# A one-hot product on TensorE for the first expert's rows, a one-hot product for the last expert's return, and a reordered router stage, in a vision tower kernel

### What does this kernel compute?

```python
def moe(x_flat, w_g, c_fc, c_proj_e):
    logits = x_flat @ w_g.T
    top_vals, top_idx = jax.lax.top_k(logits, TOP_K)
    ...
    probs = jax.nn.softmax(masked, axis=-1)
    cap = get_capacity(n_tok)
    flat_e = top_idx.reshape(-1)
    onehot = jax.nn.one_hot(flat_e, N_EXP, dtype=jnp.int32)
    pos = jnp.cumsum(onehot, axis=0) - onehot
    slot = jnp.take_along_axis(pos, flat_e[:, None], axis=1)[:, 0]
    valid = slot < cap
    ...
    dispatched = jnp.einsum('tec,td->ecd', sec, x_flat)
    h = jax.nn.gelu(jnp.einsum('ecd,edh->ech', dispatched, c_fc), approximate=False)
    out = jnp.einsum('ech,ehd->ecd', h, c_proj_e)
    return jnp.einsum('tec,ecd->td', cb, out)
```

### What was edited?

The last layer norm is split: tiles 0 to 3 are normalised, transposed and multiplied by the router weights ahead of tiles 4 and 5. The rank product uses six matmuls with wider operands in place of 21. Spin matmuls (results unused) stand ahead of the last attention product (4) and of the rank product (7). VectorE builds a one-hot of tokens by slots for expert 0 (`oh0`), and TensorE multiplies it with `xn` (`d0`), which gives expert 0's rows already transposed; its two gathers are left out. The one-hot tiles for `ix` are built in three parts. The experts run in the order fc0, pj0, rows of 1, fc1, rows of 2 and 3, pj1, then in pairs, and at the end fc6, pj6, fc7, pj7. Expert 6's results are scattered to a buffer of their own, `y6d`; expert 7's are brought back by a one-hot product (`cb`) and not scattered. The rows of experts 0 to 5 are read back and added while expert 7 is worked on.

```diff
+        y6b = big4[0:TT, NS * D:NS * D + NT * D].rearrange("p (t d) -> p t d", t=NT)
+        tokens7 = vB[0:CT, :]
+        oh0 = big2[0:TT, 6 * CAP:12 * CAP].rearrange("p (t c) -> p t c", t=NT)
+        oh7 = h1T[0:CT, :, :]
...
-        for e in range(0, ME, 2):
-            ring.add([(("xt", e + s, c), "v") for s in range(2) for c in range(2)]
-                     + [(("fc", e + s, z), "s") for s in range(2) for z in range(4)]
-                     + [(("pj", e + s, c), "v") for s in range(2) for c in range(2)])
+        ring.add([("mr", "v"), ("cs", "v"), (("d0", 0), "s"), (("d0", 1), "s"), ("ix", "v")])
+        ORDER = [("fc", 0), ("pj", 0), ("xt", 1), ("fc", 1), ("xt", 2), ("xt", 3), ("pj", 1)]
+        for e in (2, 4):
+            ORDER += [("fc", e), ("fc", e + 1), ("xt", e + 2), ("xt", e + 3), ("pj", e), ("pj", e + 1)]
+        ORDER += [("fc", 6), ("pj", 6), ("fc", 7), ("pj", 7)]
+        for what, e in ORDER:
+            ring.add([(("fc", e, z), "s") for z in range(4)] if what == "fc" else [((what, e, c), "v") for c in range(2)])
+        ring.add([(("cb", t), "v") for t in range(NT)])
...
+            sp.dma_start(tokens(y6d), zero[:, 0:NT, :]).then_inc(yd_z, 16)
...
-            sp.wait_ge(sca, 16 * NS)
+            sp.wait_ge(sca, 16 * (NS - 4))
...
+            sp.wait_ge(sca6, 32)
             for u in range(2):
                 ts = slice(3 * u, 3 * u + 3)
-                sp.wait_ge(hh, u + 1)
+                sp.dma_start(y6b[:, ts, :], tokens(y6d)[:, ts, :]).then_inc(y6_in[u], 16)
+            for u in range(2):
+                ts = slice(3 * u, 3 * u + 3)
+                sp.wait_ge(hh, 3 * u + 3)
...
-            projected(B - 1)
-
-            tr_pairs("ln4", xn, 4 * NT)
-            te.wait_ge(*ring.done(("ln4", 2)))
-            ps = take("mr")
-            for t in range(NT):
-                mm = acc(ps[0:TT, t * 8:t * 8 + 8], [(xT[0:DH, k, t * TT:(t + 1) * TT], wg[:, k, :]) for k in range(2)])
+            projected(B - 1, 4)
+
+            def logits_of(ts):
+                for t in ts:
+                    te.wait_ge(*ring.done(("ln4", t // 2)))
+                    mm = acc(pm[0:TT, t * 8:t * 8 + 8], [(xT[0:DH, k, t * TT:(t + 1) * TT], wg[:, k, :]) for k in range(2)])
+                return mm
+            tr_pairs("ln4", xn, 4 * NT, groups=range(0, 2))
+            pm = psum[ring.bank("mr")]
+            te.wait_ge(*ring.free("mr"))
+            logits_of(range(0, 4))
+            tr_pairs("ln4", xn, 4 * NT, groups=range(2, 3))
+            logits_of(range(4, 6)).then_inc(bank_full, 1)
+            ps = take("cs")
+            spin(ps, 7)
+            te.wait_ge(sel_r, 1)
+            te.matmul(ps[0:TT, 0:48], tri[:, :], selb[:, :, :], start=True, stop=False)
+            for q in range(NT - 1):
+                mm = te.matmul(ps[0:TT, 8 * (q + 1):48].rearrange("p (t n) -> p t n", n=8), tones[:, :],
+                               selb[:, q, :].unsqueeze(1).to_broadcast([TT, NT - 1 - q, 8]), start=False, stop=q == NT - 2)
             mm.then_inc(bank_full, 1)
-            ps = take("cs")
-            te.wait_ge(sel_r, 1)
-            for t in range(NT):
-                mm = acc(ps[0:TT, t * 8:t * 8 + 8], [(tones[:, :], selb[:, q, :]) for q in range(t)] + [(tri[:, :], selb[:, t, :])])
+            ps = [take(("d0", k)) for k in range(2)]
+            for t in range(NT):
+                te.wait_ge(oh0_r, t + 1)
+                for k in range(2):
+                    mm = te.matmul(ps[k][0:DH, 0:CAP], xn[:, t, k * DH:(k + 1) * DH], oh0[:, t, :], start=t == 0, stop=t == NT - 1)
+                    if t == NT - 1:
+                        mm.then_inc(bank_full, 1)
+            ps = take("ix")
+            for z in range(2 * NT):
+                if z % 4 == 0:
+                    te.wait_ge(oh_r, z // 4 + 1)
+                mm = te.matmul(ps[0:CT, 0:3 * NS], ohj[:, z, :], ohi[:, z, :, :], start=z == 0, stop=z == 2 * NT - 1)
             mm.then_inc(bank_full, 1)
-            ps = take("ix")
-            te.wait_ge(oh_r, 1)
-            acc(ps[0:CT, 0:3 * NS], [(ohj[:, z, :], ohi[:, z, :, :]) for z in range(2 * NT)]).then_inc(bank_full, 1)
-            for e in range(0, ME, 2):
-                for s in range(2):
-                    for c in range(2):
-                        ps = take(("xt", e + s, c))
-                        te.wait_ge(gat[2 * (e + s) + c], 16)
-                        for k in range(2):
-                            mm = te.transpose(ps[0:DH, k * CT:(k + 1) * CT], xg[:, 2 * (e + s) + c, k * DH:(k + 1) * DH], ident[0:CT, 0:CT])
+
+            def gathered(e):
+                for c in range(2):
+                    ps = take(("xt", e, c))
+                    te.wait_ge(gat[2 * e + c], 16)
+                    for k in range(2):
+                        mm = te.transpose(ps[0:DH, k * CT:(k + 1) * CT], xg[:, 2 * e + c, k * DH:(k + 1) * DH], ident[0:CT, 0:CT])
+                    mm.then_inc(bank_full, 1)
+            def first(e):
+                s = e % 2
+                te.wait_ge(m_fc[s], 8 * (e - s) + 16)
+                te.wait_ge(*ring.done(("xt", e, 1) if e else ("d0", 1)))
+                fc = raw1[0:DH, s * 1536:(s + 1) * 1536].rearrange("p (k n) -> p k n", k=2)
+                for z, ms in enumerate(FC):
+                    ps = take(("fc", e, z))
+                    for q, m in enumerate(ms):
+                        mm = acc(ps[:, q * CAP:(q + 1) * CAP], [(fc[:, k, m * 128:(m + 1) * 128], xe[:, s, k, :]) for k in range(2)])
+                    mm.then_inc(bank_full, 1)
+
+            def second(e):
+                s = e % 2
+                te.wait_ge(m_pj[s], 8 * (e - s) + 16)
+                pj = raw2[:, s, :].rearrange("p (m n) -> p m n", m=6)
+                te.wait_ge(*ring.done(("fc", e, 3)))
+                for c in range(2):
+                    acc(take(("pj", e, c))[0:CT, 0:D],
+                        [(heT[:, s, m, c * CT:(c + 1) * CT], pj[:, m, :]) for m in range(6)]).then_inc(bank_full, 1)
+            for what, e in ORDER:
...
+            for what, e in ORDER:
+                if what == "fc":
+                    first(e)
+                elif what == "pj":
+                    second(e)
+                else:
+                    gathered(e)
+            te.wait_ge(oh7_r, 2)
+            ps = [take(("cb", t)) for t in range(NT)]
+            for c in range(2):
+                te.wait_ge(*ring.done(("pj", ME - 1, c)))
+                for t in range(NT):
+                    mm = te.matmul(ps[t][0:TT, 0:D], oh7[:, c, t * TT:(t + 1) * TT], yo[:, NS - 2 + c, :], start=c == 0, stop=c == 1)
+                    if c == 1:
                         mm.then_inc(bank_full, 1)
-                for s in range(2):
-                    te.wait_ge(m_fc[s], 8 * e + 16)
-                    te.wait_ge(*ring.done(("xt", e + s, 1)))
-                    fc = raw1[0:DH, s * 1536:(s + 1) * 1536].rearrange("p (k n) -> p k n", k=2)
-                    for z, ms in enumerate(FC):
-                        ps = take(("fc", e + s, z))
-                        for q, m in enumerate(ms):
-                            mm = acc(ps[:, q * CAP:(q + 1) * CAP], [(fc[:, k, m * 128:(m + 1) * 128], xe[:, s, k, :]) for k in range(2)])
-                        mm.then_inc(bank_full, 1)
-                for s in range(2):
-                    te.wait_ge(m_pj[s], 8 * e + 16)
-                    pj = raw2[:, s, :].rearrange("p (m n) -> p m n", m=6)
-                    te.wait_ge(*ring.done(("fc", e + s, 3)))
-                    for c in range(2):
-                        acc(take(("pj", e + s, c))[0:CT, 0:D],
-                            [(heT[:, s, m, c * CT:(c + 1) * CT], pj[:, m, :]) for m in range(6)]).then_inc(bank_full, 1)
...
+            ac.wait_ge(var_ready, 7)
+            ac.activation(rstd[:, 0:4], rstd[:, 0:4], ACT.Sqrt).then_inc(std_ready, 1)
             yb_out(B - 1)
-            ac.wait_ge(var_ready, 7)
-            ac.activation(rstd[:, 0:NT], rstd[:, 0:NT], ACT.Sqrt).then_inc(std_ready, 1)
-            evac_scaled("ln4", 1)
+            evac_scaled("ln4", 1, range(0, 2))
+            ac.wait_ge(var_ready, 8)
+            ac.activation(rstd[:, 4:6], rstd[:, 4:6], ACT.Sqrt).then_inc(std_ready, 1)
+            evac_scaled("ln4", 1, range(2, 3))
             ac.wait_ge(mlg, 1)
             ac.activation(pv[:, :, :], pv[:, :, :], ACT.Exp).then_inc(mexp, 1)
+            for k in range(2):
+                ps = full(("d0", k))
+                ac.activation(xe[:, 0, k, :], ps[0:DH, 0:CAP], ACT.Copy, scale=flnw[:, 1, k:k + 1]).then_inc(emptied_s, 1)
...
+            def row_variance(ts):
+                own()
+                for t in ts:
+                    st(ve.bn_aggr(mv[:, t, :], bn[:, t, :]))
+                own()
+                ve.tensor_scalar(rstd[:, ts.start:ts.stop], mv[:, ts.start:ts.stop, 1], EPS, None, ALU.add).then_inc(var_ready, 1)
+
+            def norm_rows(ts, n):
+                ve.wait_ge(std_ready, n)
```

(137 more changed lines are left out.)

### What does the profiler show before the change?

One profiled execution on the slowest core, in us unless ns is written; L12 is line 12 of the kernel. 1 busy time (PEld: TensorE's weight loads), 2 busy tenths in 40 slices (PEclk: granted clock), 3 DMA queues, 4 the chain that ended last, 5 costly groups with the idle time before them and its releaser, 6 DMA issues.

```text
span 604.7 us, 9208 instructions
## 1 busy us (share of the span) xinstructions
PE 532.7 (88%) x3549; PEld 468.2 (77%) x3549; DVE 242.6 (40%) x680; ACT 183.1 (30%) x341; POOL 83.9 (14%) x83
## 2 busy tenths in 40 slices
PE   6999979999989999999999978999999754799990
PEld 4777969667788999999999857876666453699990
DVE  1641753136566233333333489543433143122212
ACT  2132432222552534344342251412321321111120
POOL 0020000002000222212022001210000001762221
PEclk9877766958999799999999999999996655699996
DMA  8950000000000221222224110020000020265414
GB/s 291 232 154 1 2 1 0 1 0 2 0 1 2 78 73 38 93 92 98 98 98 117 39 41 1 1 78 1 3 1 1 1 77 1 71 167 171 134 52 120
DMA packets 19807, 36.75 MB, mean 61 GB/s; under 512 B 6721, under 2 KB 13969, under 8 KB 18748
## 3 DMA queue, kind: packets, MB, share of 16 engines
q1 hardware_dynamic: 17212, 34.34, 18.3%
q0 software_dynamic: 2560, 1.93, 1.3%
HBM read 32.59 MB, written 4.07 MB: 61 GB/s over the span
## 4 chain that ended last, share of the span: by engine, by line
PE 52%; issue 26%; DVE 12%; POOL 5%; DMA 2%; ACT 2%; SPq 0%; POOLq 0%; DVEq 0%; ACTq 0%
PE bank L463 36%; POOL wB L1741 4%; PE bank L549 1%; DVE big L1599 1%; PE bank L827 1%; PE bank L481 1%; PE bank L788 1%; PE bank L560 1%; DMA big<-yd 1%; DVE lg L1484 1%; DVE big L1598 1%; DVE big L1474 1%; PE bank L591 1%; PE bank L468 1%; DVE big L1285 1%
## 5 line engine op out<-in xcount | busy, mean ns | idle before, releaser
L463 PE MATMUL bank<-raw,big 128*126 128x192 f32 (+1 forms) x480 | 80.0, 326 | 0.0
L463 PEld LDWEIGHTS bank<-raw,big 128*126 128x126 f32 (+1 forms) x480 | 78.2, 178 | 0.0
L463 PE MATMUL bank<-xS,wA 128*128 128x378 f32 x288 | 66.6, 339 | 0.6 <-POOL wB L1741 0.6
L1458 DVE TENSOR_TENSOR big<-bank,big 128x378 f32<-128x378 f32 x48 | 26.5, 552 | 67.3 <-PE bank L463 48.8
L463 PEld LDWEIGHTS bank<-xS,wA 128*128 128x128 f32 x288 | 51.1, 189 | 1.5 <-issue 1.5
L1741 POOL TENSOR_TENSOR wB<-raw,wA 128x768 fp32r<-128x768 f32 x16 | 28.8, 1819 | 148.6 <-ACT wA L1047 148.6
L463 PE MATMUL bank<-xS,wB 128*128 128x378 f32 x192 | 48.8, 335 | 0.0
L468 PE MATMUL bank<-ident 128*128 128x128 f32 x306 | 41.0, 299 | 4.7 <-ACT lg L1070 4.0
L468 PEld LDWEIGHTS bank<-ident 128*128 128x128 f32 x306 | 40.4, 215 | 5.6 <-ACT lg L1070 4.5
L1053 ACT ACTIVATE big<-bank 128x378 f32<-128x378 f32 x48 | 23.3, 488 | 63.1 <-PE bank L463 63.0
L463 PE MATMUL bank<-big,raw 96*128 96x190 f32 x192 | 34.4, 342 | 2.4 <-issue 2.4
(11 more groups left out here) (368 smaller groups left out, 857.8 us busy)
## 6 DMA issues: line engine op xcount, KB each, us to landing
raw<-in_fgu SPq DMA_DIRECT2D x8, 1152.0 KB, 5.1
raw<-in_mfc SPq DMA_DIRECT2D x8, 576.0 KB
raw<-in_mpj SPq DMA_DIRECT2D x8, 576.0 KB, 4.7
big<-in_w SPq DMA_DIRECT2D x5, 576.0 KB, 6.9
raw<-in_fdn SPq DMA_DIRECT2D x8, 288.0 KB, 5.2
big<-in_p SPq DMA_DIRECT2D x3, 432.0 KB, 4.5
yd<-big SPq DMA_DIRECT2D x1, 1134.0 KB
xd<-xn SPq DMA_DIRECT2D x2, 567.0 KB
```

Of the source, the lines that this page charges most:

```text
L463: mm = te.matmul(o, l, r, start=first and k == 0, stop=last and k == len(pairs) - 1)
L1458: ve.tensor_tensor(aT[s][:, m, u * HALF:(u + 1) * HALF], ps[:, 0:HALF], sg[:, 3 * u + m, :], ALU.mult).then_inc(emptied_v, 1)
```

### How fast was the old version?

| | |
|---|---|
| time, median of 3 runs | 602.45 us (601.57 to 609.07) |
| time of the profiled execution | 606.57 us |
| its span | 604.7 us |
| mean granted TensorE clock | 0.872 |
| PE busy | 532.7 us (88%) |
| DVE busy | 242.6 us (40%) |
| ACT busy | 183.1 us (30%) |
| POOL busy | 83.9 us (14%) |
| chain that ended last | PE 52%, issue 26%, DVE 12%, POOL 5%, DMA 2%, ACT 2% |

### Faster or slower?

Run time went down by 3.4%.

The changed kernel takes 581.53 us, median of 10 runs (578.17 to 588.68), against 602.05 us for the kernel before (10 runs): ratio 0.9663, 95% interval 0.9621 to 0.9706. Its profiled execution took 585.04 us with a span of 583.2 us and a mean granted clock of 0.897.

A forecast was written before the change was run, and what follows sets the result against it. Bound by PE's chain: a low-clock relay of small steps, a PE-paced expert stage, a relay of transfers. Terms put the end near 583 us on the profile's scale, 21.7 earlier; 20.5 off 602.45 gave 582 us, range 576 to 591.

The forecast's parts named there:

- Router stage: Router product ahead of dispatch, 5.30 us: with four token tiles taken ahead, about 2.5 us goes.
- Rank product: Ahead of the index product: falls from 21 matmuls, 2.38 us, to six, about 1.5 us less.
- One-hot product: Queued before the index product: 24 passes of PE, 4.0 us at full clock, 8 us at half.
- Index product's end: End of dispatch: near 508 us instead of 510.05, as nearly unbroken PE work should lift the clock.
- VectorE's extra 2 us: Ahead of the index product: the new one-hot tiles cost VectorE near 2 us.
- Start of the experts: First expert layer: starts at once after the index product, without the 9.7 us for gathers, about 11.8 us earlier.
- Expert stage: Eight experts 63.8 us, transposes and three layer changes about 3.7; PE ends near 575.5, 14.3 us earlier.
- End: After PE's last expert product: one-hot product replaces expert 7's trip, expert 6's nearly hidden; about 7.5 us for 14.9.
- The rival to slower: Dispatch and experts: half-clock products, weight loads colliding with gathers and scatters; about 615 us; slower by over 2% given 0.02.
- The 1.2 us that the forecast kept back for the lower clock: Whole kernel: 20.5 us taken from the measured 602.45, where the profile's scale gave 21.7 us earlier.

### Why was the prediction right?

The forecast was 582 us (576 to 591) and the kernel took 581.53 us. The main cause of the 20.5 us is that two relays of transfers left the path, the gather of the first expert's rows ahead of the expert stage and the scatter and reload of the last results behind it, and with them the waits of TensorE and the low clock behind the first one. With both put back, and all else of the change kept, the stretch from the last attention output to the end is 15.4 us longer, of the 21.6 us by which the change shortened it; in whole times that kernel took 0.9891 of the kernel before, where the changed one took 0.9663, a difference of 13.7 us in 602. The remaining 6.3 us, by which that kernel is still shorter than the kernel before, lie in the router stage: its index product ended 6.0 us earlier after the last attention output (24.5 for 30.5 us), and from there to the end it took 94.4 us for 94.6.

Step by step, in stretches counted from one mark, the start of the copy of the last attention output:

- **Router stage, right in direction, undersized.** The prediction gave the split layer norm 2.5 us; the logits were read 4.3 us earlier after the same mark (15.6 to 11.3 us). What it missed is the clock: in the kernel before all 24 logit passes took 5.29 us at a granted clock of 0.50, and in the changed kernel the first 16 took 2.07 us, 0.13 us a pass for 0.22; the last 8 were back at 0.23.

```profile
485.17 2.07 PE L478 MATMUL bank<-wg,xT 96*126 96x8 f32 x16 [0.58 <-ACT xT L1138]
...
489.07 1.87 PE L478 MATMUL bank<-wg,xT 96*126 96x8 f32 x8 [0.92 <-ACT xT L1138]
```

  With the spins (filler matmuls with unused results) left out, the first 16 slowed to 0.22 us again and the logits were read 2.9 us earlier than in the kernel before in place of 4.3. So the split was worth about 2.9 us, near the forecast, and the spins 1.4 us; yet without them the end came only 0.6 us later.
- **Rank product, oversized.** It was priced at 1.5 us. It did shrink, but VectorE, which needs its result, was busy with the softmax nearly as long: in the kernel before it waited only 0.70 us for the rank product. It read the logits 4.2 us earlier than before, and began the first step behind the softmax 4.85 us earlier (500.98 to 496.13): 0.65 us gained.
- **One-hot product.** It was given 4.0 us at full clock and 8 us at half; it took 6.94 us, as it began low and ended high. TensorE had stood idle for 3.18 us ahead of it, and the clock was 0.50 from 497 to 503 us. The window rows of the changed kernel show it (columns: window, its length, busy us of PE, PEld, DVE, ACT and POOL, granted clock, DMA share, GB/s):

```profile
500.00:505.00 5.00, 5.00 (x23) 4.60 (x21) 2.55 (x8) 0.36 (x2) 0.00 (x0) 0.62 0.00 0
505.00:510.00 5.00, 5.00 (x43) 5.00 (x43) 2.02 (x9) 2.56 (x5) 1.40 (x1) 1.00 0.00 0
```

- **Index product's end.** The index product turns one-hot tiles into the row numbers of the gathers. 508 us was forecast for 510.05; it was 506.9. The prediction named VectorE's extra 2 us ahead of it as a cost. VectorE took 1.47 us for the tiles, but was done by 502.7, and the index product began only at 504.76, behind the one-hot product on TensorE. With expert 0 gathered it ended 2.7 us earlier: that is the one-hot product's price.
- **Start of the experts.** Forecast 11.8 us earlier, measured 13.2 us after the same mark (40.2 to 27.0). The prediction put this down to the 9.7 us wait on the gathers and a faster way there. It did foresee that TensorE's work ahead of the experts lifts the clock, and priced all eight experts at full speed; what it did not ask is how the worth of the one-hot product divides between the two. The runs split it: with expert 0 gathered the stretch from mark to end was 8.6 us longer; with the same gathers and spin matmuls in the waits it was 4.6 us longer. So about 4.6 us of the one-hot product's worth is the wait and 4.0 us is TensorE's clock, 2.6 of them in expert 0's first layer. Each figure is from one profiled execution; the 4.6 us is borne out by a second pair at an equal mean clock of 0.913 (spans of 582.5 us against 579.2 and 579.0). The window of the kernel before in which it waited for its gathers reads:

```profile
510.00:515.00 5.00, 0.03 (x1) 0.00 (x0) 0.42 (x3) 0.00 (x0) 2.85 (x3) 0.50 0.06 15
515.00:520.00 5.00, 2.11 (x9) 1.27 (x10) 1.61 (x6) 0.00 (x0) 4.09 (x4) 0.50 0.21 44
520.00:525.00 5.00, 5.00 (x17) 5.00 (x17) 0.54 (x2) 0.49 (x1) 4.01 (x4) 0.50 0.20 48
```

  TensorE was nearly idle for 5 us and little busy for 5 more, and then ran 5 us of expert work at 1.2 GHz. The Trainium skill, TensorE: Matmul & The Clock Gate, section "HAM oscillation — how this bites in real kernels", describes how a wait for a DMA between bursts of matmuls lets the clock fall, so that the next burst starts cold. The second half agrees with the traces: the first layer of expert 0 took 6.71 us behind the gathers and 4.10 us behind the one-hot product. The first half cannot be seen in the kernel before, where the clock was 0.50 from the last attention output on and had nothing to fall from; with spins in its waits the clock was at 1.00, TensorE then stood idle for 1.88 us until a gather landed, and by 526.5 us the clock was 0.50.
- **Expert stage, near.** 67.5 us was forecast for eight experts, layer changes and transposes together; from the first layer to the last scaling it was 68.5 us (70.0 before). The weight loads kept up: between 505 and 576 us TensorE waited for nothing but 0.6 us for a gather and 2.1 us at layer changes.
- **End, near.** Expert 7's results come back by a one-hot product, and expert 6's scatter was to be nearly hidden. 7.5 us was forecast from TensorE's last expert product to the end, for 14.9 us before; it was 8.0 us. Expert 6's rows were there in time, as VectorE added them from 575.53, straight behind the last scaling. With all 16 slots scattered again it took 14.4 us, and the stretch from the first expert layer to the end grew by 7.6 us. The Trainium skill, DMA: Bandwidth & Descriptors, section "Anatomy of one DMA — SWDGE (gpsimd) path", puts the fixed cost of one such DMA at about 2.0 us, mostly completion; the chain counts 2.29 us for the last scatter, which agrees.
- **The rival to slower** wanted the one-hot and index products wholly at half clock, and waits of some 5 us for weights in each pair of experts. The one-hot product came near its part of that, 6.94 us where 8 were named, but the index product ran at full speed (2.14 us for 4.04), the granted clock was 1.00 from 505 to 520 us and 0.99 from 520 us to the end, and between 505 and 576 us no wait for a weight load is in the trace.

So the mechanism held, and the closeness of the total is in part luck. On the profile's scale the forecast was 21.7 us and the measured 21.5, but the start of the experts came 1.4 us better than forecast, the expert stage 1.0 us and the end 0.5 us worse, and these cancel; ahead of the experts the rank product was worth 0.85 us less and the split layer norm with the spins 1.8 us more than their terms. The 1.2 us that the forecast kept back for the lower clock is shown by no run. The interval of the ratio, 17.7 to 22.8 us of gain, could not have told 20.5 us from its neighbours.

### What carries over to other kernels?

Look for relays through HBM at the two ends of an expert stage: the first group of rows and the last group of results can go through a one-hot product on TensorE, while all others hide behind work. Price a removed wait twice, once for its length and once for the work behind it that ran at the lower clock (24 passes of a first layer: 6.71 us behind gathers, 4.10 behind a one-hot product). If the wait is filled with spin matmuls instead, count their length at full speed: in both kernels with filler some of it ran out 1.9 to 2.8 us early and the clock was low again for the work behind it (9.28 us for a pair of first layers, 7.98 at full speed); longer filler was not tried. And ask of each saved step on one engine what another engine was doing meanwhile: six matmuls for 21 brought 0.65 us, since the softmax on VectorE ended later anyway.

### What did the runs show of the hardware?

- The granted clock fell again where filler (spin matmuls) ran out. With spins between the first gathers of the kernel before it was 1.00 from 520.3 to 525.0 us and 0.61 from 525.0 to 530.2 us: TensorE had stood idle for 1.88 us up to 525.39, and the filler behind that did not hold the clock. The same is seen after 2.77 us of idleness ahead of the index product (expert 0 gathered, with spins) and after 3.18 us ahead of the one-hot product (changed kernel). The one-hot product, with the index product and the experts close behind, had the clock at 1.00 by its end, with spins ahead of it or not.
- The earlier stages, which none of the experiments' edits touches, differed by up to 16 us from one profiled execution to another, with other granted clocks in them, and whole-kernel ratios over 3 rounds had intervals of 0.6 to 1.3% to each side. Stretches counted from a mark agreed far better: with expert 0 gathered, the logits were read 11.27 and 11.26 us after it and the index product ended at 24.55 and 24.54 us, in two kernels whose marks lay 7.2 us apart. They still depend on the clock at the mark: with all slots scattered the logits were read at 9.1 us, as the clock was 0.91 in the 5 us behind the mark, for 0.64 in the changed kernel.
